# Attention's weighted sum with the turned probabilities as the stationary operand

## The chip, the cores and the metric

One core of a Trainium2 chip runs the kernel. The metric is device time in microseconds (us): the median of three timed runs. One further execution was profiled; its trace is what is read here.

The engines are named as the trace names them: PE is TensorE's matmuls, PEld its loads of the stationary operand, DVE VectorE, ACT ScalarE, POOL GpSimd, SP the engine that issues most DMAs.

## The reference

The kernel computes a tokenizer (patches to 5 tokens for each of 64 samples, to which 77 text tokens are joined), one attention layer, and a layer of routed experts. The change lies in the attention, over `b = 64` samples of `t = 82` tokens, `dim = 256`, `H = 16` heads of 16:

```
xn = layernorm(x) * ln_g + ln_b
q, k, v = split(xn @ w_qkv + b_qkv)            # each (64, 16, 82, 16)
scores = einsum('bhqd,bhkd->bhqk', q, k) * scale
attn = softmax(scores + bias, axis=-1)          # bias from relative positions
out = einsum('bhqk,bhkd->bhqd', attn, v)        # the weighted sum
return reshape(out) @ w_out + b_out             # added to the residual
```

All arithmetic is in float32.

## The kernel before

After the tokenizer each engine runs its own program; semaphores alone tie them together, and the order of work on each engine is written out by hand. The attention is a loop of 64 steps, one sample a step, in which the stages of up to several samples overlap. In step `b` TensorE does, in this order:

- `scores(b)` (L1338): 16 heads, each 82 queries by 82 keys, four heads at a time in row tiles of 32, into the four banks of `psS`;
- `weigh(b-2)` (L1357): the weighted sum of sample b-2. For each head the values (82 keys by 32: 16 values, a column of ones that gives the softmax's denominator, and padding) are stationary and the turned probabilities move, 82 columns. Sums come out by channel, 32 rows for each head, four heads at a time in column tiles, in `psO`;
- `turn(b-1, 0..3)` (L1347): the probabilities of sample b-1 are turned (keys to the partitions), four transposes of 82x82 for each group `g` of four heads. Between the four groups stand `xT` (L1306, turns 128 normalised tokens), `val` (L1325, the values of 128 tokens), `project` (L1381, output projection of 128 tokens) and `qk` (L1315, a quarter of the queries and keys of four samples). A tile of 128 tokens comes up every 64/41 steps, so a step has a `val`, a `project` or both;
- `turn_back(b-2)` (L1365): the sums, which ScalarE has copied to `oT` (`copy_oT`, L1577), are turned to queries again, four transposes, into `psO`;
- `turn_att(b-2)` (L1372): the divided result is turned for the projection, in `psO` too.

VectorE does in step `b`: `shift(b, 0)` and `shift(b, 1)` (L1765 row maximum, L1767 subtraction, of half the heads each), `normalise(b-2)` (L1784 reciprocal, L1786 multiplication), statistics of tiles, and `read_qk` (L1753). ScalarE does `copy_oT`, the four `copy_probT` (L1607), `exponent` for each half (L1599) and the copies of what TensorE leaves in `psQ`: `copy_xT`, `copy_val` (L1571), `copy_project`, and `copy_attT` (L1586) from `psO`.

Three things tie the engines together:

- `psQ` has three banks, which `xT`, `val`, `project`, `qk` and the four `turn`s use in the order of the list `uses`; `free(use)` makes TensorE wait until the bank's user three places earlier has been read.
- `psO` is one bank. `weigh` of the next sample waits until `copy_attT` has read it.
- `scores(b+1)` waits for both halves of `shift(b)`, which read `psS`.

The values of a tile go from `vs` (by token) to `vv` (by key of a sample, a ring of four samples) by DMAs that SP issues in order among its others (L1103): one for each piece of a sample that lies in a tile, 104 in all. `weigh(b)` waits for all pieces of its sample.

Of the kernel before, what the change touches and what calls it, by code (L numbers as in the profile page):

```python
# [15 lines left out]
NB, CIN, IMG = 64, 3, 96  # L16
# [37 lines left out]
def tokenizer_block(nc, S, I, R, A, L, big, pout, cout, ident_all):  # L54
# [22 lines left out]
    with ExitStack() as ctx:  # L77
# [826 lines left out]
def attention_space(sb):  # L904
# [9 lines left out]
         "vs": sb("vs", [128, 3, NH, 32]), "xh": sb("xh", [128, 3, C]), "hT": sb("hT", [128, 2, 1024]), "qk": sb("qk_space", [128, 2, 8 * QT])}  # L914
# [9 lines left out]
def attention_and_experts(nc, S, I, R, A, L, W, H, pc, ident_all, out):  # L924
# [17 lines left out]
    v_pieces = [sum(len(tiles_under[k]) for k in range(b % 4, b + 1, 4)) for b in range(NB)]  # L942
# [26 lines left out]
    with ExitStack() as ctx:  # L969
# [9 lines left out]
        vs = A["vs"]; vv = sb("vv", [T, 4, NH, 32])  # L979
        mx = sb("mx", [T, 2, 2, 4])  # L980
        prob_all = sb("prob", [128, 2 * HG * 4 * T])
        prob = prob_all[0:T, :].rearrange("p (r g s t) -> p r g s t", r=2, g=HG, s=4); probT = sb("probT", [T, 2, HG, 4, T])
        oT = sb("oT", [128, 4, T]); att = sb("att", [T, NH, HD])
# [71 lines left out]
        def _(sp):  # L1055
# [35 lines left out]
            for b in range(-1, NB + 4):  # L1091
# [5 lines left out]
                for n in valued(b):  # L1097
                    sp.wait_ge(S["psQ_act"], by_act["val", n])
                    for k in range(first_of[n], last_of[n] + 1):
                        lo, hi = max(128 * n, T * k), min(128 * n + 128, T * k + T)  # L1100
# [167 lines left out]
        def _(te):  # L1268
# [73 lines left out]
            def turn(b, g):  # L1342
# [155 lines left out]
            for b in range(NB):  # L1498
# [15 lines left out]
                if b >= 2:  # L1514
                    turn_back(b - 2)
# [542 lines left out]
```

## Time and profile before

| | |
|---|---|
| median of 3 runs | 632.22 us |
| the three runs | 633.29, 626.84, 632.22 us |
| profiled execution, time and span | 626.34 us, 624.5 us |
| mean granted TensorE clock | 0.982 |
| busy, share of the span: PE, PEld | 92%, 78% |
| busy: DVE, ACT, POOL | 79%, 62%, 51% |
| first `scores` to last `scores` (64 steps) | 118.75 to 488.19 us |
| TensorE clock granted in that stretch | 1.00 |

Busy time of TensorE is modelled and matmuls overlap, so a share of 92% alone does not say that TensorE is the limit. For that one reads how soon after one group of matmuls the next starts, and what the trace gives as the reason where it does not start at once. In a row of the time line an entry in brackets is idle time of the engine ahead of it and what ended it; a row "x32" holds 32 records, and its duration runs to the modelled end of the last one, which lies beyond the next row's start. A shape as `82*32 82x82` is stationary partitions by columns, then moving partitions by columns. An ordinary float32 matmul appears as two records, each with a load of the stationary operand; a transpose as one.

### The profile page before, as it was taken

Reading aid. Unit: us, or ns where it says so; the run is one execution under the profiler, and the core shown is the slowest. Engines: PE = TensorE matmul, PEld = TensorE weight load, DVE = VectorE, ACT = ScalarE, POOL = GpSimd, SP = SyncE. Lnnn points to the kernel's source line nnn. Section 1 sums busy time; section 2 is a strip of 40 time slices with the busy share of each in tenths; the row PEclk is TensorE's granted clock in tenths of the full one; section 3 lists DMA queues with packets and bytes.
Section 4 is the critical chain, followed back from the end, with each engine's and each line's share of the span. In section 5 each row is a group of like instructions: output and inputs, shape, how many; then the busy total and the mean of one; then the engine's idle time right before and its main releaser. Section 6 shows DMA issues by size and latency. Waiting matters only on the chain.

```text
span 624.5 us, 21050 instructions
## 1 busy us (share of the span) xinstructions
PE 575.2 (92%) x8224; PEld 485.2 (78%) x8224; DVE 494.0 (79%) x1023; ACT 386.0 (62%) x867; POOL 317.6 (51%) x407
## 2 busy tenths in 40 slices
PE   6999989899999999999999999999999899999950
PEld 5778867578887778888888888888897688888940
DVE  2665868799899889999988898898887757766617
ACT  1232134267767667777777777776777767777724
POOL 1520620549978577787844325655233357744430
PEclk9999999899999999999999999999999999999995
DMA  8990004111111117114343232223272337766339
GB/s 301 393 347 1 1 10 127 49 48 36 31 34 39 50 41 216 47 45 134 101 127 104 87 95 65 61 59 87 74 109 63 91 97 155 148 131 104 87 116 339
DMA packets 56846, 66.34 MB, mean 106 GB/s; under 512 B 27372, under 2 KB 43116, under 8 KB 56236
## 3 DMA queue, kind: packets, MB, share of 16 engines
q1 hardware_dynamic: 51948, 54.71, 30.4%
q0 software_dynamic: 4800, 10.27, 6.4%
q8 instruction: 67, 1.10, 0.8%
q14 instruction: 31, 0.25, 0.1%
HBM read 36.18 MB, written 18.00 MB: 87 GB/s over the span
## 4 chain that ended last, share of the span: by engine, by line
PE 66%; DVE 8%; issue 4%; ACT 2%; DMA 1%; POOL 0%; POOLq 0%; DVEq 0%; SPq 0%
PE psQ L1347 11%; PE psQ L1315 10%; PE psO L1357 7%; PE psS L1467 7%; PE psS L1338 6%; PE psO L1482 5%; PE psQ L1381 5%; PE psQ L1325 5%; PE psO L1365 4%; DVE mx L1765 2%; PE psQ L1452 2%; PE psO L1372 1%; PE psQ L1495 1%; DVE qk_space L1753 1%; PE psQ L1306 1%
## 5 line engine op out<-in xcount | busy, mean ns | idle before, releaser
L1607 ACT ACTIVATE probT<-psQ 82x328 f32<-82x328 f32 x256 | 110.1, 438 | 20.1 <-PE psQ L1347 18.5
L1765 DVE TENSOR_REDUCE mx<-psS 82x8 f32<-82x656 f32 x128 | 105.9, 828 | 11.8 <-PE psS L1338 11.4
L1347 PE MATMUL psQ<-ident_all,prob 82*82 82x82 f32 x1024 | 113.1, 236 | 0.9 <-DVE qk_space L1753 0.8
L1347 PEld LDWEIGHTS psQ<-ident_all,prob 82*82 82x82 f32 x1024 | 89.5, 120 | 28.3 <-issue 6.9
L1767 DVE TENSOR_TENSOR prob<-psS,mx 82x656 f32<-82x656 f32 x128 | 107.0, 836 | 4.4
L1599 ACT ACTIVATE prob<-prob 82x656 f32<-82x656 f32 x128 | 94.9, 742 | 4.8 <-DVE prob L1767 4.5
L1186 POOL TENSOR_TENSOR big<-big,po 128x256 f32<-128x256 f32 x41 | 29.9, 730 | 103.8 <-ACT po L1594 103.5
L1315 PE MATMUL psQ<-hT,wqkv 128*128 128x328 f32 (+10 forms) x320 | 80.5, 385 | 0.0
L1803 DVE COPY qk_space<-ex_weights 64x640 f32 x78 | 42.5, 545 | 27.0 <-PE psQ L1495 20.9
L1577 ACT ACTIVATE oT<-psO 128x328 f32<-128x328 f32 x64 | 28.4, 444 | 54.5 <-PE psO L1357 54.5
L1255 POOL DMA_INDIRECT entry_rows<-yv,slot_entry x39 | 39.2, 1006 | 34.9 <-ACT yv L1652 26.6
L1315 PEld LDWEIGHTS psQ<-hT,wqkv 128*128 128x128 f32 x320 | 50.2, 191 | 7.7
L1338 PE MATMUL psS<-qk_space 32*82 32x82 f32 x2048 | 53.0, 240 | 2.3 <-PEq L77 1.5
L1643 ACT ACTIVATE hT<-psS 128x1024 f32<-128x1024 f32 (+1 forms) x40 | 38.1, 1000 | 25.3 <-PE psS L1467 22.5
L1357 PE MATMUL psO<-probT,vv 82*32 82x82 f32 x2048 | 49.8, 237 | 1.8 <-ACT attT L1586 1.4
L1338 PEld LDWEIGHTS psS<-qk_space 32*82 32x82 f32 x2048 | 43.3, 147 | 8.9 <-DVE qk_space L717 2.0
L256 PE MATMUL tk_ps<-cwT,big 128*128 128x256 f32 x180 | 41.5, 390 | 6.2 <-DMA big<-in_patches 5.6
L1173 POOL TENSOR_SCALAR xh<-big,a_mv,a_rst 128x256 f32<-128x256 f32 x35 | 42.9, 1226 | 4.5 <-PE psQ L1306 0.8
L1467 PE MATMUL psS<-fx,qk_space 64*128 64x128 f32 x624 | 41.1, 277 | 3.7 <-issue 3.6
L256 PEld LDWEIGHTS tk_ps<-cwT,big 128*128 128x128 f32 x180 | 35.0, 196 | 11.9 <-DMA cwT<-in_conv_rows 5.6
L1357 PEld LDWEIGHTS psO<-probT,vv 82*32 82x32 f32 x2048 | 37.7, 109 | 7.8 <-ACT probT L1607 2.2
L1467 PEld LDWEIGHTS psS<-fx,qk_space 64*128 64x128 f32 x624 | 37.8, 188 | 7.5 <-issue 7.5
(277 smaller groups left out, 1141.6 us busy)
## 6 DMA issues: line engine op xcount, KB each, us to landing
fused_rows<-in_txt SPq DMA_DIRECT2D x1, 4928.0 KB, 18.3
vv<-vs SPq DMA_DIRECT2D x24, 164.0 KB
big<-in_patches SPq DMA_DIRECT2D x2, 1600.0 KB, 10.7
out<-big SPq DMA_DIRECT2D x25, 128.0 KB, 3.8
big<-entry_rows SPq DMA_DIRECT2D x6, 512.0 KB, 6.4
ex_weights<-in_wa SPq DMA_DIRECT2D x8, 320.0 KB
ex_weights<-in_wb SPq DMA_DIRECT2D x8, 320.0 KB
normed_rows<-yv SPq DMA_DIRECT2D x16, 128.0 KB
```

Of the source, the lines that this page charges most:

```text
L256: mm = te.matmul(PS8[n % 2][:, 0:C], patches[:, n, q, :], cwT[:, q, :], start=(q == 0), stop=(q == 4))
L1173: pool.tensor_scalar(xh[:, n % 3, :], H[:, n, :], mv[:, n % 4, 0:1], rst[:, n % 4:n % 4 + 1], ALU.subtract, ALU.mult).then_inc(S["xh_ready ...
L1315: mm = te.matmul(bank(("qk", 4 * q + j))[:, lo:lo + size], wqkv[:, c, 128 * j:128 * j + 128], hT[:, c, a:a + size], start=(c == 0), stop=( ...
L1338: mm = te.matmul(psS[0:T, g, s:s + T], qT[rows, par, a, t, cols], kT[rows, par, a, t, cols], start=True, stop=True)
L1347: mm = te.transpose(bank(("turn", 4 * b + g))[0:T, s * T:s * T + T], prob[:, b % 2, g, s, :], ident_all[0:T, 0:T])
L1357: mm = te.matmul(psO[32 * k:32 * k + 32, s * T:s * T + T], vv[:, b % 4, h, :], probT[:, b % 2, h % 8 // 2, 2 * (h // 8) + h % 2, :], start ...
L1467: mm = te.matmul(psH[:, f // 4, h, f % 4 * 128:f % 4 * 128 + 128], wb[rows, p % 2, f * 128:f * 128 + 128], t1T[rows, p % 2, :], start=True ...
L1599: act.activation(prob[:, b % 2, 2 * half:2 * half + 2, :, :], prob[:, b % 2, 2 * half:2 * half + 2, :, :], ACT.Exp).then_inc(S["prob_ready ...
L1607: act.activation(probT[:, b % 2, g, :, :].rearrange("p s t -> p (s t)"), bank(("turn", 4 * b + g))[0:T, 0:4 * T], ACT.Copy).then_inc(S["pr ...
L1765: v.tensor_reduce(mx[:, half, :, :], s4, X, ALU.max).then_inc(S["max_ready"], 1)
L1767: v.tensor_tensor(prob[:, b % 2, 2 * half:2 * half + 2, :, :], s4, mx[:, half, :, :].unsqueeze(3).to_broadcast([T, 2, 4, T]), ALU.subtract ...
L1803: ins = v.tensor_copy(wb[RANK * h:RANK * h + RANK, p % 2, 640 * part:640 * part + 640], WB[RANK * part:RANK * part + RANK, bass.ds(e, 1), ...
```

## The change

The probabilities of a group of four heads, laid end to end, are 328 keys. They are turned in three runs of 128 keys that overlap (keys 0, 118 and 200 onwards) in place of four of 82. Each run is then the stationary operand (128 keys by 82 queries) of one matmul for the sums of two heads, and the values move: `vb` holds them in block form, 17 columns for each of two heads (16 values and the ones), zero where a run's keys belong to another head or are taken by another run. A sample takes 12 such matmuls, and the sums come out by query, so `copy_oT` and `turn_back` go. `normalise` waits for `weigh` itself and moves between the two halves of `shift`; `exponent(b, 1)` moves behind `copy_attT`. `copy_val` writes `vs` by head group in two instructions, and the DMAs that fill `vb` are 375, of 272-byte rows. `vb` is cleared once at the start, on POOL.

The core of the diff:

```diff
             pool.memset(A["vs"][:], 1.0)
+            pool.memset(A["vb"][:], 0.0)
...
+    KEY_AT, CUT = (0, 3 * T - 128, 4 * T - 128), 128 - T
+
+    def value_parts(b, n):
+        lo, hi = max(128 * n, T * b) - T * b, min(128 * n + 128, T * b + T) - T * b
+        second = [(a, z) for a, z in ((lo, min(hi, CUT)), (max(lo, CUT), hi)) if a < z]
+        return lo, hi, second
...
                         if k >= 4:
                             sp.wait_ge(S["weigh_done"], k - 3)
-                        sp.dma_start(vv[lo - T * k:hi - T * k, k % 4, :, :], vs[lo - 128 * n:hi - 128 * n, n % RV, :, :]).then_inc(S["v_in%d" % (k % 4)], 16)
+                        lo, hi, second = value_parts(k, n)
+                        off = T * k - 128 * n
+                        sp.dma_start(vb[lo:hi, k % 4, 0, 0, :, :], vs[lo + off:hi + off, n % RV, 0, :, :]).then_inc(S["v_in%d" % (k % 4)], 16)
+                        for a, z in second:
+                            c = 0 if a < CUT else 1
+                            at = T - KEY_AT[c]
+                            sp.dma_start(vb[a + at:z + at, k % 4, c, 1 - c, :, :], vs[a + off:z + off, n % RV, 1, :, :]).then_inc(S["v_in%d" % (k % 4)], 16)
+                        at = 2 * T - KEY_AT[1]
+                        sp.dma_start(vb[lo + at:hi + at, k % 4, 1:3, 1, :, :], vs[lo + off:hi + off, n % RV, 2:4, :, :]).then_inc(S["v_in%d" % (k % 4)], 16)
...
-                for s in range(4):
-                    mm = te.transpose(bank(("turn", 4 * b + g))[0:T, s * T:s * T + T], prob[:, b % 2, g, s, :], ident_all[0:T, 0:T])
+                keys = prob[:, b % 2, g, :, :].rearrange("p s t -> p (s t)")
+                for c in range(3):
+                    mm = te.transpose(bank(("turn", 4 * b + g))[:, c * T:c * T + T], keys[:, KEY_AT[c]:KEY_AT[c] + 128], ident_all[0:T, 0:T])
...
-                for h in range(NH):
-                    k, s = h % 4, h // 4
-                    mm = te.matmul(psO[32 * k:32 * k + 32, s * T:s * T + T], vv[:, b % 4, h, :],
-                                   probT[:, b % 2, h % 8 // 2, 2 * (h // 8) + h % 2, :], start=True, stop=True, tile_position=(0, 32 * k))
+                o3 = psO[0:T, 0:NH * (HD + 1)].rearrange("p (h e) -> p h e", h=NH)
+                for g in range(HG):
+                    for c, heads in ((0, slice(2 * g, 2 * g + 2)), (2, slice(2 * g + 8, 2 * g + 10)), (1, slice(2 * g + 1, 2 * g + 9, 7))):
+                        mm = te.matmul(o3[:, heads, :], probT[:, b % 2, g, c, :], vb[:, b % 4, c, :, g, :],
+                                       start=(g == 0 and c == 0), stop=(g == HG - 1 and c == 1))
...
-            def turn_back(b):
-
-                te.wait_ge(S["oT_ready"], b + 1)
-                for s in range(4):
-                    mm = te.transpose(psO[0:T, s * 128:s * 128 + 128], oT[:, s, :], ident_all[:])
-                mm.then_inc(S["back_done"], 1)
...
-                act.activation(vs[:, n % RV, :, 0:HD], bank(("val", n))[:, 0:C].rearrange("p (h d) -> p h d", h=NH),
-                               ACT.Copy).then_inc(S["psQ_act"], 1)
+                for t in range(2):
+                    ins = act.activation(vs[:, n % RV, 2 * t:2 * t + 2, :, 0:HD],
+                                         bank(("val", n))[:, 128 * t:128 * t + 128].rearrange("p (g a d) -> p a g d", g=HG, a=2), ACT.Copy)
+                ins.then_inc(S["psQ_act"], 1)
...
-                exponent(b, 1)
                 late(b)
                 if b >= 1:
                     copy_probT(b - 1, 3)
                 if b >= 2:
                     copy_attT(b - 2)
+                exponent(b, 1)
...
-                v.wait_ge(S["back_done"], b + 1)
+                v.wait_ge(S["weigh_done"], b + 1)
...
                 shift(b, 0)
-                shift(b, 1)
                 if b >= 2:
                     normalise(b - 2)
+                shift(b, 1)
```

TensorE's order before, in a step with `xT` and `val` but no `project` (step 44), from one `scores` on; the counts are of matmuls, the shapes those of the result:

```order
L1338 MATMUL psS<-qk_space 82x82 x16
L1357 MATMUL psO<-probT,vv 32x82 x16
L1347 MATMUL psQ<-ident_all,prob 82x82 x4
L1306 MATMUL psQ<-ident_all,xh 128x128 x2
L1325 MATMUL psQ<-wqkv,hT 128x256 x2
L1347 MATMUL psQ<-ident_all,prob 82x82 x4
L1365 MATMUL psO<-ident_all,oT 82x128 x4
L1347 MATMUL psQ<-ident_all,prob 82x82 x4
L1315 MATMUL psQ<-hT,wqkv 128x160 x2
L1315 MATMUL psQ<-hT,wqkv 128x168 x2
L1347 MATMUL psQ<-ident_all,prob 82x82 x4
L1372 MATMUL psO<-ident_all,att 128x82 x2
```

And TensorE's order in the same step of the changed kernel, from the last three of the 12 matmuls of `weigh` (now L1379) on:

```order
L1379 MATMUL psO<-vb,probT 82x34 x2
L1379 MATMUL psO<-vb,probT 82x2x17
L1368 MATMUL psQ<-ident_all,prob 128x82 x3
L1326 MATMUL psQ<-ident_all,xh 128x128 x2
L1345 MATMUL psQ<-wqkv,hT 128x256 x2
L1368 MATMUL psQ<-ident_all,prob 128x82 x6
L1335 MATMUL psQ<-hT,wqkv 128x160 x2
L1335 MATMUL psQ<-hT,wqkv 128x168 x2
L1368 MATMUL psQ<-ident_all,prob 128x82 x3
L1387 MATMUL psO<-ident_all,att 128x82 x2
```

The four transposes of `turn_back` are gone from between `turn` 1 and `turn` 2, so that in a step without `project` two `turn`s (x6) stand between `val` and `qk`, and nothing else.

VectorE's order before, in the same step:

```order
L1765 TENSOR_REDUCE mx<-psS 82x8
L1767 TENSOR_TENSOR prob<-psS,mx 82x656
L1765 TENSOR_REDUCE mx<-psS 82x8
L1767 TENSOR_TENSOR prob<-psS,mx 82x656
L1784 RECIPROCAL rden<-psO 82x16
L1786 TENSOR_TENSOR att<-psO,rden 82x256
L1753 SCALAR_TENSOR_TENSOR qk_space<-psQ,ownq,qadd 128x328 x2
```

And in the changed kernel:

```order
L1769 TENSOR_REDUCE mx<-psS 82x8
L1771 TENSOR_TENSOR prob<-psS,mx 82x656
L1788 RECIPROCAL rden<-psO 82x16
L1790 TENSOR_TENSOR att<-psO,rden 82x256
L1769 TENSOR_REDUCE mx<-psS 82x8
L1771 TENSOR_TENSOR prob<-psS,mx 82x656
L1757 SCALAR_TENSOR_TENSOR qk_space<-psQ,ownq,qadd 128x328 x2
```

The reciprocal and the multiplication of `normalise` have moved ahead of the second half of `shift`.

## Rows read from the trace of the kernel before

**Rows 1.** Busy time by engine (records) from first to last `scores`; clock; DMA share, GB/s.

```profile
118.75:488.20 369.45, 363.32 (x6071) 307.37 (x6071) 331.93 (x622) 264.57 (x644) 221.59 (x293) 1.00 0.28 75
```

**Rows 2.** What TensorE's matmuls waited for there: us, times, longest.

```profile
PE psO L1372 <- DVE att L1786: 2.1, 6, 0.5
...
PE psO L1357 <- ACT probT L1607: 0.2, 1, 0.2
```

**Rows 3.** Time line of TensorE, one step: start, duration (us).

```profile
381.98 0.83 PE L1338 MATMUL psS<-qk_space 32*82 32x82 f32 x32
382.74 0.77 PE L1357 MATMUL psO<-probT,vv 82*32 82x82 f32 x32
383.44 0.48 PE L1347 MATMUL psQ<-ident_all,prob 82*82 82x82 f32 x4
383.76 0.38 PE L1306 MATMUL psQ<-ident_all,xh 128*128 128x128 f32 x2
383.99 1.03 PE L1325 MATMUL psQ<-wqkv,hT 128*128 128x256 f32 x4
384.85 0.45 PE L1347 MATMUL psQ<-ident_all,prob 82*82 82x82 f32 x4
385.14 0.60 PE L1365 MATMUL psO<-ident_all,oT 128*82 128x128 f32 x4
385.57 0.45 PE L1347 MATMUL psQ<-ident_all,prob 82*82 82x82 f32 x4
385.86 1.32 PE L1315 MATMUL psQ<-hT,wqkv 128*128 128x160 f32 x8
387.01 0.45 PE L1347 MATMUL psQ<-ident_all,prob 82*82 82x82 f32 x4
387.30 0.30 PE L1372 MATMUL psO<-ident_all,att 82*128 82x82 f32 x2
387.54 0.83 PE L1338 MATMUL psS<-qk_space 32*82 32x82 f32 x32
```

**Rows 4.** Groups of TensorE by line and shape: count, busy us, mean ns.

```profile
L1338 PEld LDWEIGHTS psS<-qk_space 32*82 32x82 f32 x2048 | 43.3, 147 | 8.9 <-DVE qk_space L717 2.0 <-issue 1.4
...
L422 PEld LDWEIGHTS tk_ps<-cols,wqkv 128*128 128x128 f32 x24 | 2.8, 192 | 0.1
L422 PE MATMUL tk_ps<-cols,wqkv 128*128 128x1 f32 x24 | 2.7, 247 | 0.0
...
L1315 PE MATMUL psQ<-hT,wqkv 128*128 128x128 f32 x16 | 2.4, 274 | 0.0
L1315 PE MATMUL psQ<-hT,wqkv 128*128 128x40 f32 x16 | 2.3, 272 | 0.0
```

**Rows 5.** ScalarE: the copy of `val` in that step; a copy of 128 columns elsewhere.

```profile
385.05 0.38 ACT L1571 ACTIVATE vs<-psQ 128x256 f32<-128x256 f32 x1 [0.37 <-PE psQ L1325]
...
L1636 ACT ACTIVATE fx<-psQ 128x128 f32<-128x128 f32 x19 | 5.3, 278 | 0.7 <-PE psQ L1452 0.7
```

**Rows 6.** Time line of VectorE, the same step.

```profile
382.88 0.84 DVE L1765 TENSOR_REDUCE mx<-psS 82x8 f32<-82x656 f32 x1
...
384.51 0.83 DVE L1765 TENSOR_REDUCE mx<-psS 82x8 f32<-82x656 f32 x1
...
386.12 0.24 DVE L1784 RECIPROCAL rden<-psO 82x16 f32<-82x16 f32 x1
386.40 0.42 DVE L1786 TENSOR_TENSOR att<-psO,rden 82x256 f32<-82x256 f32 x1
```

**Rows 7.** Time line of TensorE, the last whole step.

```profile
483.00 0.83 PE L1338 MATMUL psS<-qk_space 32*82 32x82 f32 x32
...
487.89 0.36 PE L1372 MATMUL psO<-ident_all,att 82*128 82x82 f32 x2 [0.51 <-DVE att L1786]
488.19 0.83 PE L1338 MATMUL psS<-qk_space 32*82 32x82 f32 x32
```

**Rows 8.** The value DMAs on SP: ns to issue one (least, median, most), first and last start.

```profile
L1103 SPq DMA_DIRECT2D vv<-vs x104: 548/682/862, 121.1 to 482.1; - x104
```

More of the change, by code:

```diff
@@ L913, in attention_space @@
          "mv6": sb("a_mv6", [128, 6, 2]), "rst6": sb("a_rst6", [128, 6]),
-         "vs": sb("vs", [128, 3, NH, 32]), "xh": sb("xh", [128, 3, C]), "hT": sb("hT", [128, 2, 1024]), "qk": sb("qk_space", [128, 2, 8 * QT])}
+         "vs": sb("vs", [128, 3, NH, 32]), "vb": sb("vb", [128, 4, 3, 2, HG, HD + 1]), "xh": sb("xh", [128, 3, C]), "hT": sb("hT", [128, 2, 1024]), "qk": sb("qk_space", [128, 2, 8 * QT])}
     A["qT"], A["kT"] = (A["qk"][:, k, :].rearrange("p (r a t n) -> p r a t n", r=2, a=2, t=2) for k in range(2))
@@ L941, in attention_and_experts @@
     tiles_under = [range(T * b // 128, (T * b + T - 1) // 128 + 1) for b in range(NB)]
-    v_pieces = [sum(len(tiles_under[k]) for k in range(b % 4, b + 1, 4)) for b in range(NB)]
+    KEY_AT, CUT = (0, 3 * T - 128, 4 * T - 128), 128 - T
[3 more added lines that the diff above has]
+        return lo, hi, second
+    parts_of = [sum(2 + len(value_parts(b, n)[2]) for n in tiles_under[b]) for b in range(NB)]
+    v_pieces = [sum(parts_of[k] for k in range(b % 4, b + 1, 4)) for b in range(NB)]
     def valued(b):
@@ L978, in attention_and_experts @@
         slots = R["list"].rearrange("p j -> (p j)").rearrange("(n a) -> n a", a=1)
-        vs = A["vs"]; vv = sb("vv", [T, 4, NH, 32])
+        vs = A["vs"][:].rearrange("p r h e -> p (r h e)")[:, 0:RV * NH * (HD + 1)].rearrange("p (r s g e) -> p r s g e", r=RV, s=4, g=HG)
+        vb = A["vb"]
         mx = sb("mx", [T, 2, 2, 4])
         prob_all = sb("prob", [128, 2 * HG * 4 * T])
-        prob = prob_all[0:T, :].rearrange("p (r g s t) -> p r g s t", r=2, g=HG, s=4); probT = sb("probT", [T, 2, HG, 4, T])
-        oT = sb("oT", [128, 4, T]); att = sb("att", [T, NH, HD])
+        prob = prob_all[0:T, :].rearrange("p (r g s t) -> p r g s t", r=2, g=HG, s=4); probT = sb("probT", [128, 2, HG, 3, T])
+        att = sb("att", [T, NH, HD])
         attT = sb("attT", [128, 2, RA]); rden = sb("rden", [T, NH, 1])
@@ L1513, in _ @@
                     turn(b - 1, 1)
-                if b >= 2:
-                    turn_back(b - 2)
                 for n in projected(b):
@@ L1531, in _ @@
             turn(NB - 1, 1)
-            turn_back(NB - 2)
             low(0)
@@ L1539, in _ @@
             low(1)
-            turn_back(NB - 1)
             project(NTL - 2)
@@ L1570, in copy_val @@
                         act.wait_ge(S["v_in%d" % (k % 4)], 16 * v_pieces[k])
-                act.activation(vs[:, n % RV, :, 0:HD], bank(("val", n))[:, 0:C].rearrange("p (h d) -> p h d", h=NH),
-                               ACT.Copy).then_inc(S["psQ_act"], 1)
-            def copy_oT(b):
-                act.wait_ge(S["weigh_done"], b + 1)
-                act.activation(oT[:].rearrange("p s t -> p (s t)"), psO[:, 0:4 * T], ACT.Copy).then_inc(S["oT_ready"], 1)
+                for t in range(2):
+                    ins = act.activation(vs[:, n % RV, 2 * t:2 * t + 2, :, 0:HD],
+                                         bank(("val", n))[:, 128 * t:128 * t + 128].rearrange("p (g a d) -> p a g d", g=HG, a=2), ACT.Copy)
+                ins.then_inc(S["psQ_act"], 1)
             def copy_attT(b):
@@ L1606, in copy_probT @@
                     act.wait_ge(S["weigh_done"], b - 1)
-                act.activation(probT[:, b % 2, g, :, :].rearrange("p s t -> p (s t)"), bank(("turn", 4 * b + g))[0:T, 0:4 * T],
+                act.activation(probT[:, b % 2, g, :, :].rearrange("p c t -> p (c t)"), bank(("turn", 4 * b + g))[:, 0:3 * T],
                                ACT.Copy).then_inc(S["probT_ready"], 1)
@@ L1678, in _ @@
             for b in range(NB):
-                if b >= 2:
-                    copy_oT(b - 2)
                 if b >= 1:
@@ L1704, in _ @@
                     copy_pair((b - NB + 4) // 2)
-            copy_oT(NB - 2)
             copy_probT(NB - 1, 0)
@@ L1712, in _ @@
             gelu(0, 0)
-            copy_oT(NB - 1)
             gelu(0, 1)
@@ L1779, in normalise @@
             def normalise(b):
-                v.wait_ge(S["back_done"], b + 1)
+                v.wait_ge(S["weigh_done"], b + 1)
                 v.wait_ge(S["attT_ps"], b)
-                o3 = psO[0:T, :].rearrange("p (h e) -> p h e", h=NH)
+                o3 = psO[0:T, 0:NH * (HD + 1)].rearrange("p (h e) -> p h e", h=NH)
                 v.reciprocal(rden[:], o3[:, :, HD:HD + 1]).then_inc(S["rden_ready"], 1)
```

1 line of the change is left out of this document (removed).

## The prediction

> **What bounds the kernel now.** I first read the busy times of the attention's 64 steps, 369.45 us of the 624.5 us span: TensorE 363.32 us busy, VectorE 331.93, ScalarE 264.57, at full clock [rows 1]. Since TensorE's share is modelled, I read next what its matmuls waited for in that stretch: 8 waits, 7.1 us in all, the first and the last of which are shown [rows 2]. Then the time line of one step [rows 3]: each group of matmuls starts where the one before it has been issued, and the step's 5.56 us (381.98 to 387.54) are the sum of these distances. So TensorE's issue is the bound in nearly every step: what is added to it is paid, what is taken off is gained, up to VectorE's work, 37.5 us below the stretch. The copies of `oT` on ScalarE and their latency are off the path: TensorE does `turn` 0, `xT`, `val` and `turn` 1 meanwhile and starts `turn_back` without a wait [rows 3]. The question is therefore TensorE's time alone, a step at a time, and then which covers the shorter parts take away.
>
> **The weighted sum.** Now it takes 0.70 us (382.74 to 383.44) [rows 3]: 32 records, four at a time in column tiles, each moving 82 columns. Afterwards there are 12 matmuls of two records, 24 loads of 82 stationary columns, each followed by 34 moving columns, one after the other over the whole array. No row has this shape. What sets such a pair's pace shows where little moves behind a wide load: 24 records with ONE moving column are busy 2.7 us; less the last one's own 0.25 us that is 2.45 / 23 = 107 ns each, and their loads give (2.8 - 0.19) / 23 = 113 ns [rows 4]. So a load of 128 columns paces at 107 to 113 ns however little moves. It overlaps the moving part: four groups of four records with 128 and with 40 moving columns take 2.4 and 2.3 us [rows 4]. For 82 columns: scaled by 82/128 it is 69 to 72 ns; by the loads' durations, 147 ns against 192 [rows 4], it is 113 - 45 = 68. I take 71, between 67 and 75. A first group behind tiled matmuls pays some 0.035 us more (the `turn` behind `weigh` takes 0.32 us to the next start, 383.44 to 383.76, the later one 0.29, 387.01 to 387.30 [rows 3]). So 24 x 0.071 + 0.035 = 1.74 us, **+1.04 us a step**. A lower end is a load at half that pace, an upper one a load that the moving part does not hide; both are rivals below.
>
> **The turns.** Four transposes take 0.285 us, 71 ns each [rows 3]. The new ones have 128 stationary columns and 82 moving. That is the shape of `turn_att`, whose two records stand 0.30 us with a last record of 0.23, so 70 ns apart [rows 3]: a transpose is paced by what moves. Three take 0.21 us: **-0.07 us** for three `turn`s, and **-0.11** for the first, which no longer stands behind tiled matmuls. `turn_back`'s 0.43 to 0.44 us go (385.14 to 385.57 [rows 3]). Sum of a step: 1.04 - 0.11 - 0.21 - 0.44 = **+0.28 us**. In the 57 steps 2 to 58 that is **+16.0 us**; step 1 has turns alone, -0.3.
>
> **Covers that go.** In a step with `val` but no `project`, `qk` takes the bank of `val` three uses later. The copy of `val` starts 0.20 us behind the start of `turn` 1 (385.05 against 384.85 [rows 3, 5]) and takes 0.38 us; `turn` 1, `turn_back` and `turn` 2 covered it with 1.01 us. Now two instructions of 128 columns, 0.28 us each [rows 5], the second some 0.18 behind the first by the spacing of such copies, end 0.66 us after `turn` 1 starts, a release follows about 0.04 later, and TensorE has only 2 x 0.215 = 0.43 us of turns: it waits **0.27 us**. There are 22 such steps with `qk`: **+5.9 us**. In steps with `project` its 0.86 us cover it. The copies of `probT` get shorter and `oT`'s go: nothing, ScalarE is no bound.
>
> **The division.** VectorE waits for `weigh` instead of `turn_back`. Its first half of `shift` ends 0.90 + 1.63 = 2.53 us after `scores` starts [rows 3, 6], `weigh` ends at 0.76 + 1.74 + some 0.2 for the last record's result = 2.7. So VectorE waits 0.15 us at `normalise`; queued behind it are `shift(b, 1)`, the statistics and `read_qk`. The division's two operations are 0.24 and 0.42 us [rows 6], and the second half ends at 2.7 + 0.64 + 1.63 = 4.97 us; the next `scores` waits for that, and comes at 5.6 us or later as long as `qk` is there. The last five steps have no `qk`; they were set by the division behind both halves (TensorE waits 0.51 us for it, the step is 5.19 us [rows 7]) and become some 4.95 us: **-1.2 us**. The order of `exponent(b, 1)` and `copy_attT` costs nothing: its user, `turn` 2 of the next step, is over 3 us away.
>
> **Behind the loop** the last `weigh` adds 1.04 us in front of the last two projections, `turn_back` gives 0.44 back, and the wait for the turned result absorbs a little: **+0.5**. Clearing `vb` is hidden: POOL waits at the start anyway.
>
> **The DMAs.** 375 issues take the place of 104. At 0.68 us each (0.55 to 0.86 [rows 8]) SP spends 255 us of some 390 on them, 9.1 issues or 6.2 us a tile, of which one comes every 9.6 us, and some 1.5 us of other issues. It fits, and a sample's values are used two steps after they are computed. I take nothing.
>
> Sum: 16.0 - 0.3 + 5.9 - 1.2 + 0.5 = **+21 us**. From the profiled execution's own 626.34 us (1.8 beyond its span) that gives 647; the median of the runs shown, 632.22, lies 5.9 above it, and I predict against that: **653 us**.
>
> **Rivals.**
> *A load is not hidden.* If a load over the whole array waited until the matmul ahead of it is through, a pair would take 71 + 29 (34 of 82 columns at 70 ns) = 100 ns, `weigh` 2.44 us, 62 steps x 0.7 = 43 us more: 696 us. Against it stand the equal times for 40 and 128 moving columns [rows 4]. The Trainium skill, "TensorE: Matmul & The Clock Gate", Part 3, says that a load overlaps matmuls in flight only when its row group differs, which speaks for this rival; by that rule the time is this rival's, and the trace of before does not agree with it. Chance 0.05.
>
> *SP becomes the bound.* Where an issue of these short rows takes over 0.88 us (9.6 less 1.5, by 9.1), just beyond the largest of the 104, SP falls behind for good, and first `weigh` waits, then `copy_val`. At 1.0 us it is 9.1 x 0.12 = 1.1 us for each of 41 tiles, 45 us less what slack the ring of four absorbs (some 10 us): 670 to 690 us. For it: three or four issues a piece, some with a two-part pattern. Against it: the issue's length hardly follows its size in the rows of before. Chance 0.11.
>
> *The loads are cheap* (not slower): transposes load 128 columns and do not pay 107 ns for it [rows 3]. If the loads of `probT` ran at that pace, 36 ns for 82 columns with 34 moving, `weigh` would take 0.90 us and a step lose 0.56: 57 steps give -32, with the wait at `qk` and the ends 605 us, VectorE being near. It decides from the pair's pace: below 57 ns the kernel is not slower. Against it: ordinary float32 loads of 82 columns stand at 147 ns in `scores`, and the one-column row is ordinary float32 too [rows 4]. Chance 0.06.
>
> *The added work fills waits.* If the 7.1 us of waits [rows 2] went wholly, no wait at `qk` arose and a pair took 67 ns: 62 x 0.1 = 6.2 less, so 21 - 7 - 6 - 6 = +2: 634 us. Chance 0.08.
>
> **The numbers.** The forecast, 640 to 667, has 0.66; the rivals 0.30; 0.04 is left for what I do not see (a lower clock, contention). The range takes in a pair of 67 to 75 ns (6 us each way), the wait at `qk` between nothing and 0.35 us, the spread of the runs before (626.84 to 633.29) and the nearer part of SP's rival: **637 to 676**. Under 1% no measurement of this kernel tells a change from none. Slower by more (over 638.5): the forecast but for its low edge, the first two rivals and most of the rest, 0.83; within 1%: 0.10; faster: the cheap loads and a little, 0.07.
>
> **What would show it.** `weigh`'s row of 24 records some 1.74 us from the next start, with loads near 147 ns; each `turn` 0.21 us; a wait of TensorE at `qk` for ScalarE's copy of `val`, 0.2 to 0.3 us in about 22 steps; VectorE waiting 0.1 to 0.2 us for `psO` ahead of the reciprocal; no wait of `weigh` for value DMAs. It is wrong if the pair's pace is not near 71 ns, if TensorE's row of waits grows past 15 us, or if the granted clock falls below 1.00 in the loop.

## The result and the profile after

| | before | after |
|---|---|---|
| median of the runs | 629.62 us (626.29 to 633.29, 10 runs) | 656.59 us (655.59 to 661.2, 10 runs) |
| profiled execution, its span | 626.34 us, 624.5 us | 658.61 us, 656.8 us |
| first to last `scores` | 369.4 us | 397.3 us |
| ahead of it, behind it | 118.75, 136.3 us | 121.55, 137.9 us |

The ratio is 1.0445, 95% interval 1.0408 to 1.0481: slower by 27 to 28 us. Where executions ran slow at a lower granted clock (two of `e9_weigh_later`, one of `e11_one_table`), the ratios below leave them out and the medians do not. The profiled executions lie 32.3 us apart: 27.9 in the attention loop, 1.6 behind it and 2.8 ahead of it, where the program is the same but for the clearing on POOL, and TensorE's clock was 0.97 instead of 0.99 (with the same program ahead of the loop, `e9_weigh_later` below has 117.9 us at 1.00 there).

The loop's row, in the columns of [rows 1] (stretch; then busy time and records of TensorE, its loads, VectorE, ScalarE and POOL; clock; DMA share; GB/s):

```profile
121.55:518.86 397.31, 388.53 (x5089) 341.39 (x5090) 336.82 (x622) 221.17 (x625) 221.15 (x292) 1.00 0.21 56
```

TensorE's busy time follows the stretch and the clock stays full; VectorE has 60 us to spare, ScalarE 176. TensorE's time line of the step that answers to [rows 3] (start, duration, line, what, records; in brackets idle time ahead and what ended it):

```profile
404.13 0.83 PE L1358 MATMUL psS<-qk_space 32*82 32x82 f32 x32
404.89 1.95 PE L1379 MATMUL psO<-vb,probT 128*82 128x34 f32 x24
406.67 0.41 PE L1368 MATMUL psQ<-ident_all,prob 82*128 82x82 f32 x3
406.92 0.38 PE L1326 MATMUL psQ<-ident_all,xh 128*128 128x128 f32 x2
407.14 1.03 PE L1345 MATMUL psQ<-wqkv,hT 128*128 128x256 f32 x4
408.01 0.59 PE L1368 MATMUL psQ<-ident_all,prob 82*128 82x82 f32 x6
408.80 1.35 PE L1335 MATMUL psQ<-hT,wqkv 128*128 128x160 f32 x8 [0.20 <-ACT vs L1583]
409.99 0.38 PE L1368 MATMUL psQ<-ident_all,prob 82*128 82x82 f32 x3
410.20 0.30 PE L1387 MATMUL psO<-ident_all,att 82*128 82x82 f32 x2
410.43 0.83 PE L1358 MATMUL psS<-qk_space 32*82 32x82 f32 x32
```

The step is 6.30 us (404.13 to 410.43), 0.74 more than the 5.56 of [rows 3]. Read as distances between starts: `weigh` 1.78 us (0.70), the first `turn` 0.25 (0.32), two `turn`s 0.79, of which the wait for ScalarE's copy of `val` is all beyond 2 x 0.215, `turn` 3 0.21 (0.29), and `turn_back`'s 0.43 is gone. Over the loop the stages add up, in us: `weigh` +65.1, `turn`s -21.1 without their waits for a bank (3.4 of it waits behind `turn` 3 that the old kernel had), `turn_back` -27.3, the wait at `qk` +8.3 (0.36 us in each of 22 steps, and once ahead of `turn` 3 in a step without `qk`), a wait at `project` +1.7 (6 steps), `project` itself +1.7 (mostly 0.90 us instead of 0.87), the other stages -0.5; sum 27.9, as in the table.

That wait in ScalarE's time line of the same step:

```profile
408.21 0.45 ACT L1583 ACTIVATE vs<-psQ 128x128 f32<-128x128 f32 x2 [0.44 <-PE psQ L1345]
408.54 0.38 ACT L1615 ACTIVATE probT<-psQ 128x246 f32<-128x246 f32 x1
```

and in the waits of the whole span (us, times, longest; the load of `qk` first, then its first matmul):

```profile
PEld psQ L1335 <- ACT vs L1583: 7.0, 21, 0.3
...
PE psQ L1335 <- ACT vs L1583: 4.2, 21, 0.2
```

The copy ends at 408.66, and `qk` starts 0.14 behind that; matmul and load wait side by side, so the two rows are not added. The value DMAs, as [rows 8], now three lines (ns to issue one: least, median, most):

```profile
L1117 SPq DMA_DIRECT2D vb<-vs x104: 554/720/1939, 123.9 to 517.5; - x104
```

```profile
L1121 SPq DMA_DIRECT2D vb<-vs x167: 569/723/1343, 124.8 to 518.9; - x167
```

```profile
L1123 SPq DMA_DIRECT2D vb<-vs x104: 637/740/1102, 126.3 to 519.6; - x104
```

No matmul waited for them; a copy of `val` did, twice, 1.1 us in all. The groups that answer to [rows 4] (count, busy us, mean ns, idle ahead):

```profile
L1379 PE MATMUL psO<-vb,probT 128*82 128x34 f32 x1536 | 124.5, 240 | 0.9 <-ACT attT L1594 0.8
L1379 PEld LDWEIGHTS psO<-vb,probT 128*82 128x82 f32 x1536 | 117.4, 153 | 6.3 <-ACT probT L1615 0.9
```

A record stands 240 ns though only 34 columns move, the starts lie 73 ns apart (median of the 1472 distances within a `weigh`), and the load takes 153 ns.

The last whole step, as [rows 7] but with VectorE's part, shows the moved division:

```profile
513.55 0.83 PE L1358 MATMUL psS<-qk_space 32*82 32x82 f32 x32 [0.19 <-DVE prob L1771]
...
518.86 0.56 PE L1358 MATMUL psS<-qk_space 32*82 32x82 f32 x17 [0.58 <-DVE prob L1771]
```

```profile
514.44 0.84 DVE L1769 TENSOR_REDUCE mx<-psS 82x8 f32<-82x656 f32 x1 [1.03 <-PE psS L1358]
515.31 0.84 DVE L1771 TENSOR_TENSOR prob<-psS,mx 82x656 f32<-82x656 f32 x1
516.39 0.25 DVE L1788 RECIPROCAL rden<-psO 82x16 f32<-82x16 f32 x1 [0.24 <-PE psO L1379]
516.68 0.42 DVE L1790 TENSOR_TENSOR att<-psO,rden 82x256 f32<-82x256 f32 x1
517.02 0.83 DVE L1769 TENSOR_REDUCE mx<-psS 82x8 f32<-82x656 f32 x1
517.88 0.84 DVE L1771 TENSOR_TENSOR prob<-psS,mx 82x656 f32<-82x656 f32 x1
```

VectorE waits 0.24 us for `weigh` (0.15 in the prediction), but its second half ends at 518.72, 5.17 us behind the start of `scores`, and the next `scores` waits for it: the step is 5.31 us, where it was 5.19.

### The profile page after: what moved, and what is told of

Same layout as the page of the kernel before. It is cut to its first block, busy times and chain, and to the rows that moved or that the text cites. A ratio compares the mean times of both kernels' runs of the same rounds, so it can differ in the third digit from the quotient of the medians.

```text
span 656.8 us, 19251 instructions
## 1 busy us (share of the span) xinstructions
PE 604.1 (92%) x7200; PEld 523.4 (80%) x7200; DVE 499.8 (76%) x1023; ACT 340.8 (52%) x844; POOL 319.0 (49%) x408
## 4 chain that ended last, share of the span: by engine, by line
PE 68%; DVE 4%; SPq 3%; issue 2%; ACT 2%; DMA 2%; POOL 0%; POOLq 0%; DVEq 0%; ACTq 0%
PE psO L1379 17%; PE psQ L1335 10%; PE psS L1358 7%; PE psQ L1368 6%; PE psS L1482 6%; PE psQ L1345 5%; PE psO L1497 5%; PE psQ L1396 5%; PE psQ L1467 2%; ACT vs L1583 1%; PE psQ L1510 1%; PE psO L1387 1%; PE psQ L1326 1%; DMA big<-entry_rows 1%; DVE mx L1769 1%
## 5 line engine op out<-in xcount | busy, mean ns | idle before, releaser
L1615 ACT ACTIVATE probT<-psQ 128x246 f32<-128x246 f32 x256 | 93.8, 377 | 152.0 <-PE psQ L1368 150.2
L1379 PE MATMUL psO<-vb,probT 128*82 128x34 f32 x1536 | 124.5, 240 | 0.9 <-ACT attT L1594 0.8
L1379 PEld LDWEIGHTS psO<-vb,probT 128*82 128x82 f32 x1536 | 117.4, 153 | 6.3 <-ACT probT L1615 0.9
L1368 PEld LDWEIGHTS psQ<-ident_all,prob 82*128 82x128 f32 x768 | 81.1, 145 | 17.6 <-issue 1.5
L1368 PE MATMUL psQ<-ident_all,prob 82*128 82x82 f32 x768 | 91.5, 237 | 0.4 <-ACT vs L1583 0.2
L257 PE MATMUL tk_ps<-cwT,big 128*128 128x256 f32 x180 | 42.9, 399 | 6.3 <-DMA big<-in_patches 5.8
L1396 PE MATMUL psQ<-wout,attT 128*128 128x256 f32 x164 | 44.1, 391 | 1.3 <-ACT attT L1594 0.5
L1757 DVE SCALAR_TENSOR_TENSOR qk_space<-psQ,own,kadd 128x328 f32<-128x328 f32 x60 | 30.7, 553 | 17.7 <-PE psQ L1335 17.7
```

Source lines behind the costliest of these rows:

```text
L257: mm = te.matmul(PS8[n % 2][:, 0:C], patches[:, n, q, :], cwT[:, q, :], start=(q == 0), stop=(q == 4))
L1368: mm = te.transpose(bank(("turn", 4 * b + g))[:, c * T:c * T + T], keys[:, KEY_AT[c]:KEY_AT[c] + 128], ident_all[0:T, 0:T])
L1379: mm = te.matmul(o3[:, heads, :], probT[:, b % 2, g, c, :], vb[:, b % 4, c, :, g, :], start=(g == 0 and c == 0), stop=(g == HG - 1 and c = ...
L1396: mm = te.matmul(bank(("project", n))[:, 0:C], attT[:, c, a:a + 128], wout[:, c, :], start=(c == 0), stop=(c == 1))
L1615: act.activation(probT[:, b % 2, g, :, :].rearrange("p c t -> p (c t)"), bank(("turn", 4 * b + g))[:, 0:3 * T], ACT.Copy).then_inc(S["prob ...
```

## The experiments

Each ratio is against the kernel before, run beside it on the same chip.

**What sets the pace of a pair: the load.** `e1_load64` loads only 64 of the 82 queries as stationary columns:

```diff
+                nq = T if b == 0 else 64
...
-                        mm = te.matmul(o3[:, heads, :], probT[:, b % 2, g, c, :], vb[:, b % 4, c, :, g, :],
+                        mm = te.matmul(o3[0:nq, heads, :], probT[:, b % 2, g, c, 0:nq], vb[:, b % 4, c, :, g, :],
```

> The changed kernel, but from the second sample on the weighted sum loads 64 of the 82 queries as the stationary operand (the other 18 queries are left out of the sum); everything else is as it was. Theory (the load of the stationary columns sets a pair's pace, 73 ns for 82 columns): the pace falls to 57 to 60 ns, the weighted sum from 1.78 to about 1.43 us, and 61 steps give about -21 us against the changed kernel, near 636 us, some 1% above the kernel before. Rival 1 (a record has a fixed price of about 73 ns whatever is loaded): no change, 657 us. Rival 2 (TensorE is not what sets the step): the sum gets shorter and the time falls by under 5 us.

`e2_move68` keeps the load and doubles what moves:

```diff
-                        mm = te.matmul(o3[:, heads, :], probT[:, b % 2, g, c, :], vb[:, b % 4, c, :, g, :],
...
+                            g2 = 2 * (g // 2)
+                            mm = te.matmul(psO[0:T, 272:340], probT[:, b % 2, g, c, :], vb[:, b % 4, c, :, g2:g2 + 2, :],
```

> The changed kernel, but from the second sample on each matmul of the weighted sum moves 68 columns of the values instead of 34 (two head groups at once, into columns that nobody reads; the division works on the first sample's sums, so the attention's output is left out). The load of 82 columns is as it was. Theory (the moving part is hidden beneath the next load): the pair's pace stays at 73 ns, the time within 3 us of the changed kernel's 657. Rival (the moving part adds to the load, or is what sets the pace): 34 more columns at 0.83 ns are 28 ns for each of 24 pairs, +0.68 us a step, +42 us, near 699 us.

Measured, two executions of each: `e1_load64` 643.1 us (1.0234, 1.0147 to 1.0321), `e2_move68` 658.8 us (1.0484, 1.0392 to 1.0575). Their groups of `weigh`, 64 columns loaded, then 68 moving:

```profile
L1380 PEld LDWEIGHTS psO<-vb,probT 128*64 128x64 f32 x1512 | 92.9, 138 | 6.3 <-ACT probT L1616 0.9 <-issue 0.4
```

```profile
L1384 PE MATMUL psO<-vb,probT 128*82 128x68 f32 x1512 | 124.3, 238 | 0.8 <-ACT attT L1599 0.8
```

and the loop of the first, in the columns of rows 1:

```profile
118.90:502.10 383.20, 374.09 (x5089) 324.39 (x5089) 333.39 (x622) 220.77 (x624) 221.23 (x292) 1.00 0.22 58
```

With 64 columns loaded, starts lie 58 ns apart and the loop is 14.1 us shorter; with 68 moving they still lie 73 apart, a record stands 238 ns as before, and the loop is 397.4 us long. So the pace follows the loaded columns, some 0.9 ns each, and the moving ones are hidden. That fells the rival of a load that is not hidden. The time of `e1_load64` is still 7 us above the 636 expected: `weigh` came to 1.52 us and not 1.43, as the next `turn` starts 155 ns behind its last record (73 in the changed kernel); why, no run shows.

**The DMAs and the moved division.** `e3_dma104` fills `vb` with one DMA a piece, as many as before; `e5_order_back` puts the division behind both halves of `shift` and `exponent(b, 1)` ahead again:

```diff
-                        for a, z in second:
-                            c = 0 if a < CUT else 1
-                            at = T - KEY_AT[c]
-                            sp.dma_start(vb[a + at:z + at, k % 4, c, 1 - c, :, :], vs[a + off:z + off, n % RV, 1, :, :]).then_inc(S["v_in%d" % (k % 4)], 16)
-                        at = 2 * T - KEY_AT[1]
-                        sp.dma_start(vb[lo + at:hi + at, k % 4, 1:3, 1, :, :], vs[lo + off:hi + off, n % RV, 2:4, :, :]).then_inc(S["v_in%d" % (k % 4)], 16)
```

> The changed kernel with 104 DMAs for the values instead of 375: only the first head of each group of four is sent, the others' values are left out (their places hold ones). Theory (TensorE sets the step, the DMAs land in time): within 3 us of the changed kernel, ratio to the kernel before 1.040 to 1.049. Rival (SP's issues, 0.72 us each, delay the sums or the copies of values): the 271 issues less give 1% or more back, ratio 1.035 or lower.

```diff
                 shift(b, 0)
-                if b >= 2:
-                    normalise(b - 2)
                 shift(b, 1)
+                if b >= 2:
+                    normalise(b - 2)
...
+                exponent(b, 1)
                 late(b)
```

> The changed kernel with the old order of the softmax: the division stands behind both halves again (it still waits for the weighted sum alone), and the second exponential stands ahead of the last copy of the turned probabilities. Theory (the order lies off the path in the 57 steps with queries-and-keys work: VectorE's division would end 4.85 us after the scores start, TensorE turns the result 6.0 us after): within 3 us, a little more in the last five steps alone, where the turned result waits again; ratio 1.042 to 1.050. Rival 1 (the division between the halves holds up the scores or the queries and keys): the old order is faster by over 1%. Rival 2 (the new order is what keeps the loss down): the old order is slower by over 1%, ratio 1.055 or more.

Measured: 655.54 us (1.0438, 1.0375 to 1.05) and 657.17 us (1.0499, 1.0414 to 1.0583). Neither the 271 added issues nor the moved division is worth anything here that three rounds show. By the traces the old order makes the loop 398.2 us long, not 397.3: the last four whole steps take 21.96 us with it, 21.31 with the new order.

**The wait at `qk`.** First `val` was moved ahead of `weigh`, on TensorE and ScalarE:

```diff
+                for n in valued(b):
+                    val(n)
                 if b >= 2:
                     weigh(b - 2)
...
-                for n in valued(b):
-                    val(n)
```

> The changed kernel with the values of a tile computed ahead of the weighted sum in each step (and ScalarE's copy of them, and the bank's place in the list, moved likewise), so that the weighted sum and a turn stand between that matmul and the next use of its bank. Theory (TensorE waits 0.36 us at the queries and keys in each of 22 steps because the turning back that covered the copy is gone): the 22 waits go, -8 us, near 649 us, ratio to the kernel before 1.030 to 1.034. Rival (the wait goes to another user of the three banks, or VectorE is late in these steps): under 3 us gained, ratio 1.040 or more.

Measured: 664.97 us (1.0601, 1.0553 to 1.0649), 8 us slower, not faster: the rival in its first form, the wait goes to another user of the banks. TensorE in a step with `xT`, `val` and `project`, and ScalarE's copy of `turn` 0:

```profile
325.31 0.41 PE L1368 MATMUL psQ<-ident_all,prob 82*128 82x82 f32 x3
325.55 0.38 PE L1326 MATMUL psQ<-ident_all,xh 128*128 128x128 f32 x2
325.77 0.38 PE L1368 MATMUL psQ<-ident_all,prob 82*128 82x82 f32 x3
326.27 1.10 PE L1396 MATMUL psQ<-wout,attT 128*128 128x256 f32 x4
```

```profile
325.75 0.38 ACT L1615 ACTIVATE probT<-psQ 128x246 f32<-128x246 f32 x1 [1.52 <-PE psQ L1368]
```

`val` had stood between `turn` 0 and `turn` 1 and covered the copy of `turn` 0. Without it the user of that bank, here `project`, waits: the copy ends at 326.13, `project` starts at 326.27, and `turn` 1 and the wait take 0.50 us instead of 0.215. Where no `project` follows, `turn` 2 or `qk` waits like this. So all but one of the 22 steps with `val` and `qk` but no `project` keep their length, the ten with `xT`, `val` and `project` get 0.36 us longer, and of the loop's 7.6 us more the rest lies mostly in the last four whole steps, 3.6 us. There `val` ahead of `weigh` delays the sums, VectorE's division waits for them and `scores` for VectorE (two of these steps are 1.6 us longer), and one step of 7.42 us ran at a granted clock of 0.60. VectorE waits for `weigh` in most other steps with `val` too (of the whole span):

```profile
DVE rden L1788 <- PE psO L1379: 40.3, 41, 5.0
```

In the steps with `qk` that costs next to nothing: in the whole loop `scores` waited for VectorE four times, 3.5 us.

The second try left `val` where it was and moved `weigh` itself between `val` and `qk`, where it stands ahead of `project` too, and the division behind both halves:

```diff
-                if b >= 2:
-                    weigh(b - 2)
                 if b >= 1:
                     turn(b - 1, 0)
...
                 if b >= 1:
                     turn(b - 1, 1)
+                if b >= 2:
+                    weigh(b - 2)
...
                 shift(b, 0)
-                if b >= 2:
-                    normalise(b - 2)
                 shift(b, 1)
+                if b >= 2:
+                    normalise(b - 2)
```

> The changed kernel with weigh moved on TensorE from ahead of turn 0 to behind turn 1, and the division behind both halves of the softmax, so that VectorE finds the sums when it gets there. Theory (the wait at qk for the copy of val comes from turn_back's lost cover): weigh's 1.74 us now stand between val and qk; the wait of 0.36 us in 23 steps (8.3 us) goes, and the 0.28 us at project in 6 steps (1.7 us): 647 us, ratio 1.03. The earlier move of val ahead of weigh only shifted the wait because VectorE's reciprocal then came to wait for weigh; here its place is moved too. Rival: TensorE's stage lengths absorb it elsewhere (VectorE's division now ends late and the scores wait, or turn 0 behind the tiled scores costs 0.1 us a step): 652 to 660.

(The reason given there for the miss of `e4_val_first` is not what its trace shows; see above.) Measured: 646.28 us (1.028, 1.023 to 1.033), the 647 expected. Its loop and a step with `val`, but no `project`:

```profile
117.94:506.50 388.56, 384.42 (x5090) 339.59 (x5090) 335.27 (x622) 229.52 (x623) 221.82 (x292) 1.00 0.22 58
```

```profile
394.76 0.83 PE L1358 MATMUL psS<-qk_space 32*82 32x82 f32 x32
395.52 0.43 PE L1368 MATMUL psQ<-ident_all,prob 82*128 82x82 f32 x3
395.79 0.39 PE L1326 MATMUL psQ<-ident_all,xh 128*128 128x128 f32 x2
396.01 1.03 PE L1345 MATMUL psQ<-wqkv,hT 128*128 128x256 f32 x4
396.87 0.38 PE L1368 MATMUL psQ<-ident_all,prob 82*128 82x82 f32 x3
397.09 1.88 PE L1379 MATMUL psO<-vb,probT 128*82 128x34 f32 x24
398.81 0.41 PE L1368 MATMUL psQ<-ident_all,prob 82*128 82x82 f32 x3
399.05 1.32 PE L1335 MATMUL psQ<-hT,wqkv 128*128 128x160 f32 x8
```

No wait at `qk` any more; most of the steps of 6.29 us are now 5.89. The loop is 8.8 us shorter, and as the division's old place alone gains nothing (`e5_order_back`), the move of `weigh` does it. `weigh` takes 1.72 us where it no longer stands behind tiled matmuls, 0.06 less than 1.78; the first `turn`, which stands there now, takes 0.27 instead of 0.25, and `project` 0.95 instead of 0.90.

**Sums by channel, as before, with the new turns.** If the loads of 82 columns are the cost, the probabilities should move again. `e6_by_channel` has 64 tiled records, 32 for the values and 32 for the sums, each sum repeated over its head's 16 channels, so that no `turn_att` is needed either; VectorE divides 128x164 straight into `attT`. `e7_by_channel_val_first` adds the early `val`.

```diff
+                for kind in range(2):
+                    for k, (c, t) in enumerate(((0, 0), (1, 0), (1, 1), (2, 1))):
+                        at = (2 * kind + t) * T
+                        for g in range(HG):
+                            w = oneb[:, k, :] if kind else vb[:, b % 4, k, 32 * g:32 * g + 32]
+                            mm = te.matmul(psO[32 * g:32 * g + 32, at:at + T], w, probT[:, b % 2, g, c, :],
...
-                v.reciprocal(rden[:], o3[:, :, HD:HD + 1]).then_inc(S["rden_ready"], 1)
+                v.reciprocal(rden[:].rearrange("p c t -> p (c t)"), psO[:, 2 * T:4 * T]).then_inc(S["rden_ready"], 1)
```

> The changed kernel with the operands of the weighted sum exchanged: the values are stationary in blocks of 32 columns (two heads of 16), four head groups at a time in column tiles, the turned probabilities of 128 keys move; a second such round with ones in place of the values gives each channel its own denominator. So the sums come out by channel, VectorE divides straight into the projection's operand, and turning the result and copying it go. Three turns a group and the 375 DMAs stay. Theory (TensorE's issue is the bound, four tiled matmuls share one pace of 71 ns): 64 records in 16 rounds are 1.14 us and 0.14 of change between tilings, 1.28 against 1.78; turning the result and its change of tiling 0.24 becomes 0.10; together about -0.6 us a step, -37 us, near 620 us, 1 to 2% below the kernel before. Rival 1 (VectorE, 337 us of work in the loop, which gains some 4, takes over): it stays between 625 and 640 us. Rival 2 (loading for column tiles of 128 partitions costs more than for 82): over 640 us.

> The kernel of the sums by channel with the values computed ahead of the weighted sum as well. Theory (both add up, as both are TensorE's time): -8 us against the sums by channel alone, near 612 us, 2.5 to 3% below the kernel before. Rival (VectorE is the bound by then, about 341 us of work in a loop of 353): under 4 us gained, the trace then shows TensorE waiting for the subtraction or for the queries and keys to be read.

Measured: 659.76 us (1.0497, 1.0452 to 1.0541) and 672.61 us (1.0716, 1.0675 to 1.0757): two misses. `weigh` did come to 1.28 us, but the loop of the first reads

```profile
118.50:519.40 400.90, 359.25 (x7411) 301.00 (x7411) 380.23 (x631) 213.00 (x555) 222.90 (x293) 0.99 0.25 70
```

VectorE is busy 380 us instead of 337, TensorE 359 instead of 389. Its reciprocal of 128x164, and what TensorE now waits for:

```profile
L1773 DVE RECIPROCAL rden<-psO 128x164 f32<-128x164 f32 x61 | 71.4, 1170 | 1.5 <-PE psO L1389 1.4
```

```profile
PE psS L1364 <- DVE prob L1756: 29.2, 37, 1.9
```

The reciprocal's 1.17 us, against 0.25 for 82x16, would make VectorE the bound.

To test that, `e8_by_channel_ln` takes the reciprocal to ScalarE, which has time, as the exponential of the negated logarithm; `e10_both` also moves `weigh` behind `turn` 1:

```diff
+            def invert(b):
...
+                act.activation(flat, psO[:, 2 * T:4 * T], ACT.Ln).then_inc(S["rden_ready"], 1)
+                act.wait_ge(S["rden_ready"], 2 * b + 1)
+                act.activation(flat, flat, ACT.Exp, scale=-1.0).then_inc(S["rden_ready"], 1)
...
-                v.reciprocal(rden[:].rearrange("p c t -> p (c t)"), psO[:, 2 * T:4 * T]).then_inc(S["rden_ready"], 1)
```

> The kernel with sums by channel again (64 tiled records, no turn of the attention), but VectorE is relieved: the reciprocal of 128x164 sums, 1.17 us on VectorE there, is made on ScalarE as the exponential of the negated logarithm (two operations of 128x164, some 0.28 us each), and VectorE is left with one multiplication of 0.33 us, put behind both halves of the softmax. If it was VectorE that took the gain (its wait ahead of the scores, 27 us above the least length of that stage), the loop falls to TensorE's sum of the stages' least lengths, 63 x 5.66 = 357 us, plus the wait at qk: 620 us, between 612 and 630, and VectorE's busy time in the loop falls from some 388 to some 316 us. Rival: the time went for another reason than VectorE (the tiled weigh's own switches, the banks): then it stays at 655 to 665. Second rival: logarithm and exponential each load a table of ScalarE's, 1.28 us a load by the row of the kernel's two loads, 2.6 us a step: ScalarE becomes the bound and the kernel is slower than 660.

> Sums by channel with the reciprocal on ScalarE and weigh behind turn 1: both of the above. Theory: both gains add, 620 less 10 gives 610 us, ratio 0.97: a kernel faster than the one before, with the same values in block form by DMA and the same turns of 128 keys, so that the loads of 82 columns and the lost cover are all that the change costs. Rival: VectorE or ScalarE binds first, at 620 to 630.

Measured: 846.72 us (1.3468, 1.3416 to 1.352) and 769.34 us (1.2238, 1.219 to 1.2285): the second rival of `e8_by_channel_ln`. Its rows for ScalarE:

```profile
L1605 ACT ACT_TABLE_LOAD x64 | 82.1, 1283 | 1.2
L1607 ACT ACT_TABLE_LOAD x64 | 82.1, 1283 | 1.1
```

Logarithm and exponential each load their own table, each time. The Trainium skill, "ScalarE: Activation LUTs", "Table sets: the hidden batching unit", names a set that holds both functions; these two runs did not get it by themselves. The last pair loads that set by name once ahead, and the set of the expert stage once behind:

```diff
+            act.preload_act_table_set("natural_log_exp_and_others")
...
+            act.preload_act_table_set("gelu_and_others")
             gelu(0, 0)
```

> The kernel with the reciprocal on ScalarE lost 2 x 64 loads of a table, 1.28 us each (128 more of them in its rows, 164 us). Here one set of tables that holds both the exponential and the logarithm is loaded once ahead, and the set of the expert stage once behind; the last piece's reciprocal stays on VectorE. If the tables alone were to blame, what was expected of that kernel comes now: VectorE some 316 us busy in the loop, no wait ahead of the scores to speak of, 620 us, between 612 and 630. Rival: VectorE is still late through its wait for ScalarE's two operations (it multiplies behind both halves and has some 1 us to spare): 630 to 645.

> The same with weigh behind turn 1, which took 10 us off the changed kernel. If the two gains add: 610 us, ratio 0.97, clearly below the kernel before. Rival: weigh's results now come later (3.6 us into a step of 5.6), the division on ScalarE and VectorE ends later still, and VectorE's work of the next step moves behind: 618 to 630.

Measured: 628.05 us (0.9979, 0.9949 to 1.0009) and 624.24 us (0.993, 0.9906 to 0.9954). Their loops:

```profile
117.74:487.76 370.02, 357.95 (x7408) 297.41 (x7408) 315.29 (x570) 241.65 (x674) 221.72 (x291) 0.99 0.26 75
```

```profile
121.88:486.32 364.44, 359.99 (x7408) 301.55 (x7408) 315.58 (x570) 250.45 (x676) 221.46 (x292) 1.00 0.27 76
```

The 128 loads are gone, VectorE is at the 315 us expected, and the loop is back at the length before the change. The move of `weigh` takes 5.6 us off the loop and 3.8 us off the median, where 10 were expected; `e12_one_table_weigh_later` is the only kernel of this study faster than the one before, by 0.5 to 0.9%, less than the 1% under which the prediction counts no change. So VectorE was the bound of `e6_by_channel`, and the tables that of `e8_by_channel_ln`. Both kernels stay above what was expected of them, 620 and 610 us. In the first, VectorE waits for ScalarE's reciprocal (of the whole span):

```profile
DVE attT L1796 <- ACT rden L1609: 29.9, 39, 2.8
```

In the second that row is 16.4 us in 30 waits, and most steps that take 5.89 us in `e9_weigh_later` take 5.48. What keeps it at 624 was not tried further; by the rows its TensorE is busy 360 of 364 us.

## Why the prediction was right, and where not

The direction, its reason and roughly the size (+21 us forecast; 27 measured in the medians) held; several terms were too small, and one had the wrong sign. That 653 lies so near 656.6 is partly luck. The forecast was added to a median of three runs, 632.2, which ten runs put at 629.6. And two errors cancel in part: in steps 2 to 58 steps of the same kind got longer by the same 0.33, 0.39, 0.71 or 0.75 us, 31.2 us in all, where 21.9 was forecast; but some steps of the old kernel held waits that the added work filled, some 3.8 us, so that 27.4 came out. The prediction had that as a rival alone, all or nothing, and no term for a part of it. (What it calls 8 waits are 8 rows, of 15 waits.)

- **The pair.** 73 ns instead of 71, so `weigh` is 1.78 us, not 1.74. That the load sets the pace and the moving part hides behind it was read off a row of loads with one moving column and one of equal times for 40 and 128 [rows 4]; the first two runs show it for this very shape. The Trainium skill, "TensorE: Matmul & The Clock Gate", Part 3, would have a load overlap only where its row group differs: here every load is over the whole array, 34 and 68 moving columns give 73 ns alike, and the measurement decides.
- **The turns.** 0.215 us where 0.21 was said; the first one 0.25. I had taken that part of its cost for gone; in `e2_move68` it is, so what brings it about stays open. With the pair, the four terms of a step come to 1.08 - 0.07 - 0.22 - 0.44 = 0.35 us, and not 0.28. A step with `val` and `project` is 0.39 us longer, one with the wait 0.75.
- **The wait at `qk`.** The mechanism was right, and `e9_weigh_later` shows it by taking it away. The size was not: 0.36 us each, not 0.27, in the 22 steps foreseen and in one of the last. Copy and release came as estimated (408.21 + 0.45 = 408.66), but then `qk` starts only 0.14 later, where I had put 0.04.
- **A wait not foreseen.** In 6 steps with `xT` and `project` but no `val`, `turn` 1 and the wait behind it take 0.50 us instead of 0.215, 1.7 us in all. `project` takes `turn` 0's bank, whose copy `turn_back` covered too: in one of them the copy ends at 200.99 and the load of `project` starts at 201.10. I had said that the copies of `probT` cost nothing. With `weigh` moved the wait is gone here as well.
- **The last five steps: the step that failed.** The forecast was -1.2 us, some 4.95 us a step. The four whole ones in the loop took 5.47, 5.32, 5.21 and 5.31 us, where they had taken 5.19 to 5.22: +0.5 us together. I let the division start 2.7 us behind `scores`, and counted 0.64 and 1.63 us behind it. In the last step the reciprocal starts 2.84 behind (513.55 to 516.39), and the second half ends 2.33 later, at 5.17; the release of the next `scores` follows. So the moved division, with a longer `weigh` ahead of it, bounds such a step instead of the old one. The step of 5.47 us has a `val` and a `project`, and TensorE's own stages fill it: the next `scores` does not wait. With the old order (`e5_order_back`) the four took 0.65 us more.
- **Behind the loop** 1.6 us instead of 0.5; not looked into. **Ahead of it** the 2.8 us of the profiled executions come with a lower clock, ahead of anything that the change moves.
- **The DMAs** cost nothing, as said: medians of 0.72 to 0.74 us an issue for 0.68, and `e3_dma104` leaves the time where it is.

The rival "loads are cheap" would have needed a pair of 57 ns; with 64 columns the pair is at 58, and that kernel is still 2% slower, as the whole costs more than was forecast. A bound VectorE, no rival for this kernel, is what the variant by channel ran into.

## What to carry over

On the engine that sets the time, price an ordinary matmul by the larger of two paces, what it loads and what it moves (the transposes here, 128 columns loaded and 82 moved, went by what they move). Making the probabilities stationary turned 82 moving columns of a tiled group into 82 loaded ones of the whole array, and that alone cost 65 us against some 45 that the shorter turns and the missing `turn_back` saved. When work between two uses of a bank goes, look for the copy that it covered, and mend it by moving other long work between them; but ask first what the moved work covered where it stood, or the wait only moves. A new layout can cost another engine more than it saves here (a reciprocal on 16 times the elements), and an operation moved to an idle engine brings its own fixed costs (a table load for each change of function).

## What the runs showed that was not expected

- The reciprocal on VectorE takes 1170 ns for 128x164 but 249 for 82x16, by these two some 6 ns a column (an estimate), while the multiplication of 128x164 took 329 ns.
- A logarithm and an exponential in turn cost 2 x 1283 ns of table loads each time, unless the set with both is asked for by name.
- A first matmul or transpose behind tiled matmuls costs 0.03 to 0.06 us more, whichever it is: 1.78 against 1.72 us for `weigh`, 0.27 against 0.215 for a `turn`.
